# The layer norm between attention and MLP of layer 1: its statistics and norms placed elsewhere in the instruction streams

### What does this kernel compute?

```python
x = _layernorm(x + _L1_attn_ref(x, ...), axis=-1)   # 32 heads, softmax attention, output projection
x = _layernorm(x + _L1_ffn_ref(x, ...), axis=-1)    # dequantised weights, silu(x @ gate) * (x @ up) @ down

def _layernorm(x, axis=-1, eps=1e-05):
    m = jnp.mean(x, axis=axis, keepdims=True)
    v = jnp.var(x, axis=axis, keepdims=True)
    return (x - m) / jnp.sqrt(v + eps)
```

### What was edited?

In step 32 VectorE takes the statistics of tile `s` in slot `s`, one tile behind the additions, for tiles 0 to 6. In slot 3 it also aggregates tiles 0 to 3 and writes the norms of tiles 0 and 1. Behind the last step come the statistics of tile 7, the aggregates of tiles 4 to 7, and the norms of tiles 2 and 3. GpSimd takes only the root of the first half in the attention's block; that of the second half stands in the MLP's block, behind the scaling of the first gate weights. In the MLP's block VectorE has the low parts of tiles 0 to 3, then the norms of tiles 4 to 7, then the zeros of the down weights, and the low parts of tiles 4 to 7 last. ScalarE splits the first gate and up weights one tile earlier, and TensorE transposes four tiles, not five, ahead of the first product.

```diff
@@ attention, gpsimd
-            ln.pool_root(pool)
+            ln.pool_root(pool, (0,))
@@ attention, vector
                     if output(h, b, cur, rest, s):
                         add_output(*output(h, b, cur, rest, s))
+                    if peeled(h, HEADS) and s < NT - 1:
+                        statistics(s)
+                        if s == CH - 1:
+                            for t in range(CH):
+                                ln.aggregate(dve, t)
+                            for t in range(CH // 2):
+                                ln.vector_norm(dve, t)
+
+            def statistics(t):
+
+                dve.wait_ge(y_added, NT * (HEADS - 1) + t + 1)
+                ln.tile_stats(dve, t)
 
             steps(dve, step)
-            for t in range(NT):
-                dve.wait_ge(y_added, NT * (HEADS - 1) + t + 1)
-                ln.vector_stats(dve, t)
+            statistics(NT - 1)
+            for t in range(CH, NT):
+                ln.aggregate(dve, t)
+            for t in range(CH // 2, CH):
+                ln.vector_norm(dve, t)
@@ MLP, gpsimd
                 pool.tensor_tensor(deq[i][:, :], deq[i][:, :], raw_s[b][i], ALU.mult).then_inc(scaled, 1)
+                if isinstance(j, int) and j == 0 and i == GATE:
+                    ln_in.pool_root(pool, (1,))
                 pool.wait_ge(dq_hi, 3 * j + i + 1)
@@ MLP, scalar
             for t in range(NT):
                 ln_in.scalar_high(act, ln_banks, t)
-                if t in (CH - 1, CH):
-                    weight_high(0, 0, (GATE, UP)[t - CH + 1])
+                if t in (CH - 2, CH - 1):
+                    weight_high(0, 0, (GATE, UP)[t - CH + 2])
             weight_high(0, 0, DOWN)
@@ MLP, tensor
                     if half == 0:
-                        for t in (range(CH + 1), range(CH + 1, NT))[kind]:
+                        for t in (range(CH), range(CH, NT))[kind]:
                             ln_in.tensor_transpose(pe, ln_banks, t)
@@ MLP, vector
             subtract_zeros(0, 0, GATE)
-            ln_in.vector(dve, ln_banks, 0, 3)
+            ln_in.vector_low(dve, ln_banks, 0)
             subtract_zeros(0, 0, UP)
-            ln_in.vector(dve, ln_banks, 3)
+            for t in range(1, CH):
+                ln_in.vector_low(dve, ln_banks, t)
+            for t in range(CH, NT):
+                ln_in.vector_norm(dve, t)
             subtract_zeros(0, 0, DOWN)
+            for t in range(CH, NT):
+                ln_in.vector_low(dve, ln_banks, t)
             steps(dve, step)
```

More of the change, by code:

```diff
@@ L2024, in step @@
                                            ALU.add).then_inc(y_odd, 1)
-            for i in range(3):
-                dequantise(0, 0, i)
+            dequantise(0, 0, GATE)
+            dequantise(0, 0, UP)
+            dequantise(0, 0, DOWN)
             steps(pool, step)
```

### Where does the old version spend its time?

The page is one execution under the profiler, slowest core; times in us unless marked ns, Lnnn a source line. Parts: engine busy times, 40 slices in busy tenths (PEclk is TensorE's granted clock), DMA queues, the critical chain, the costliest instruction groups (busy, mean ns, idle before and its releaser), DMA issues. The chain is left out here.

```text
span 3009.8 us, 55475 instructions
## 1 busy us (share of the span) xinstructions
PE 2886.3 (96%) x15712; PEld 2506.9 (83%) x15712; DVE 2236.4 (74%) x3420; ACT 1590.8 (53%) x3145; POOL 1952.6 (65%) x1525
## 2 busy tenths in 40 slices
PE   7999999999999977999999999999999999986998
PEld 5888888888888857898899899989898989975886
DVE  6787887887887856777777777777777777775555
ACT  4444444444444423666666666666666666652221
POOL 7777777777777632666666666666656666655664
PEclk9999999999999999999999999999999999998999
DMA  4334334334334401665666656666666656555551
GB/s 123 116 107 122 101 106 122 101 106 122 101 106 122 123 25 51 198 209 193 204 203 200 204 194 202 196 204 204 196 203 197 204 191 207 194 193 181 151 144 41
DMA packets 310073, 464.10 MB, mean 154 GB/s; under 512 B 30464, under 2 KB 220928, under 8 KB 305792
## 3 DMA queue, kind: packets, MB, share of 16 engines
q1 hardware_dynamic: 272336, 328.37, 37.8%
q10 hardware_dynamic: 37680, 135.02, 11.3%
HBM read 293.41 MB, written 169.87 MB: 154 GB/s over the span
## 5 line engine op out<-in xcount | busy, mean ns | idle before, releaser
L1660 ACT ACTIVATE b_prob<-b_s_ps,b_shift 128x1024 f32<-128x1024 f32 x256 | 286.1, 1118 | 347.2 <-DVE b_shift L1810 339.5
L82 PE MATMUL b_pj_kq<-b_w_hi,xT_hi 128*128 128x384 f32 x1008 | 351.8, 349 | 26.4 <-DVE b_nat L1786 24.5
L83 PE MATMUL b_pj_kq<-b_w_lo,xT_hi 128*128 128x384 f32 x1008 | 343.0, 340 | 0.0
L84 PE MATMUL b_pj_kq<-b_w_hi,xT_lo 128*128 128x384 f32 x1008 | 342.7, 340 | 0.0
L1816 DVE STREAM_TRANSPOSE b_blocks<-b_prob 128x1024 f32<-128x1024 f32 x256 | 317.3, 1239 | 28.4 <-ACT b_prob L1660 27.8
L1567 POOL TENSOR_TENSOR b_rstd<-b_mean_sq,power 128x4 f32<-128x4 f32 x128 | 129.0, 1008 | 320.7 <-DVE b_mean_sq L1796 314.1
L1582 POOL TENSOR_TENSOR b_pT_lo<-b_pT_lo,b_pT_hi 128x1024 fp32r<-128x1024 f32 x128 | 305.0, 2405 | 19.4 <-ACT b_pT_hi L1649 19.4
L1582 POOL TENSOR_TENSOR pT_lo<-pT_lo,pT_hi 128x1024 fp32r<-128x1024 f32 x128 | 305.0, 2406 | 13.9 <-ACT pT_hi L1649 13.9
L1810 DVE TENSOR_REDUCE b_shift<-b_s_ps 128x1 f32<-128x1024 f32 x256 | 306.8, 1199 | 2.7 <-PE b_s_ps L84 2.7
L82 PEld LDWEIGHTS b_pj_kq<-b_w_hi,xT_hi 128*128 128x128 f32 x1008 | 190.4, 189 | 63.4 <-DVE b_nat L1786 48.1
L1341 POOL TENSOR_TENSOR b_w_lo<-b_w_raw,b_w_hi 128x512 fp32r<-128x512 f32 x96 | 124.1, 1294 | 152.0 <-ACT b_w_hi L1334 134.5
(11 more groups left out here) (345 smaller groups left out, 9382.6 us busy)
## 6 DMA issues: line engine op xcount, KB each, us to landing
bounce<-b_blocks ACTq DMA_DIRECT2D x256, 512.0 KB, 3.5
pT_lo<-bounce SPq DMA_DIRECT2D x512, 128.0 KB, 3.1
b_pT_lo<-bounce SPq DMA_DIRECT2D x512, 128.0 KB, 2.8
kv_bounce<-a_kv_blocks SPq DMA_DIRECT2D x128, 256.0 KB, 3.8
a_kv_raw<-kv_bounce SPq DMA_DIRECT2D x32, 1024.0 KB, 4.8
b_w_raw<-in_w SPq DMA_DIRECT2D x32, 768.0 KB, 5.1
b_w_raw<-in_w SPq DMA_DIRECT2D x95, 256.0 KB, 3.2
a_w_raw<-in_w SPq DMA_DIRECT2D x32, 256.0 KB, 3.1
```

Of the source, the lines that this page charges most:

```text
L82: pe.matmul(out, w_hi, x_hi, start=first, stop=False, skip_group_check=partial)
L83: pe.matmul(out, w_hi, x_lo, start=False, stop=False, skip_group_check=partial)
L84: return pe.matmul(out, w_lo, x_hi, start=False, stop=last, skip_group_check=partial)
L1660: act.activation(prob[t % 2][:, :], s_ps[t % 2][:, :], ACT.Exp, bias=shift[:, t:t + 1], accum_out=row_sum[:, t:t + 1]).then_inc(exp_done, 1)
```

### How fast was the old version?

| | |
|---|---|
| median of 3 runs | 3012.76 us (3007.79 to 3013.55) |
| the profiled execution | 3011.74 us, span 3009.8 us |
| PE busy | 2886.3 us, 96% |
| DVE busy | 2236.4 us, 74% |
| POOL busy | 1952.6 us, 65% |
| ACT busy | 1590.8 us, 53% |

### Faster or slower?

New time over old: 0.9968, so close to no change.

The changed kernel takes 3003.54 us (median of 8 runs, 3001.86 to 3007.52), the kernel before 3013.29 us (8 runs, 3007.79 to 3016.55). The ratio is 0.9968 with a 95% interval of 0.9958 to 0.9978, so the change saves 9.6 us (6.6 to 12.7). The profiled execution took 3004.29 us, with a span of 3002.2 us.

What follows compares the result with a forecast made beforehand. TensorE was taken to bound the kernel nearly everywhere except between attention's last addition and the MLP's first output tile. Savings of 4.2 and 4.7 us sum to 8.9, less 0.5 for new waits: 3004.4 us, range 3001.0 to 3008.5.

Steps and rivals of the forecast that it cites:

- First stretch: End of attention to the MLP's start: statistics taken tile by tile in VectorE's idle time save about 4.2 us.
- The early norms: Attention's last steps: two norms wait for GpSimd's root, end near 2735.4, just before VectorE's next needed work at 2735.61.
- Second stretch: MLP's first transpose to its first output tile: 28.0 us fall to 23.3 us, saving about 4.7 us.
- 0.5 us off for new waits between GpSimd and ScalarE: Whole forecast: 0.5 us deducted from the summed gain of 8.9 us for new waits between these two engines.
- The chain through the down weights: MLP's first block: down weights' zeros, subtracted only at 2761.73 behind all norms and low parts, delay the first output tile.
- Both gains stay: Behind the MLP's first output tile: TensorE is the limit, 16.53 busy of 16.60 us, so nothing saved earlier is lost.
- The slower way: Low clock through four further products, 2.3 us more each, and attention's last tiles held up 2 us: 3015 us.

### Why was the prediction right?

**The measured cause.** The change takes 9.6 us (6.6 to 12.7) off a kernel of 3013.29 us. It shortens two stretches in which TensorE waited on other engines, the norm between the blocks and the MLP's first block, and TensorE is busy 16.59 of 16.60 us behind them, so nothing is given back. The halves were run apart: with the attention's part alone the kernel took 3007.68 us (ratio 0.9985, 0.9976 to 0.9994), with the MLP's part alone 3008.36 us (0.9983, 0.9974 to 0.9992). These are 4.5 and 5.1 us (each give or take 2.7), and their sum is the 9.6 us of the whole. In the traces the attention's part alone shortens the stretch from GpSimd's last low parts to the MLP's first transpose, 15.62 us in place of 17.77, and hardly the next (27.62 in place of 27.99). The MLP's part alone shortens the stretch from there to the first output tile, 23.38 us in place of 27.99, and leaves the first at 17.78. What does it in the first stretch is that two statistics and two norms are left behind the last addition, where there were eight and four. In the second it is above all that VectorE prepares the first down weights ahead of its late low parts, which is worth 2.9 of the 4.4 us.

- *The forecast of 3004.4 us, range 3001.0 to 3008.5,* held: 3003.54 us. That it came so close is in part luck. The forecast counts on a gain of 8.4 us in the two stretches; in the two profiled executions they gave 2.56 + 4.44 = 7.0 us. The other 2.6 us of the measured 9.6 lie outside these stretches or between the profiled executions and the medians, within the interval of the measurement, and no trace here locates them.
- *First stretch, 4.2 us from the statistics taken in idle slots:* the mechanism was right. The profiled execution shows only 2.56 us, because TensorE's granted clock over the attention's last passes was 0.53 in it and 1.00 in the profiled execution before. I had not allowed for that. The step missed by 1.6 us in this trace. An estimate with the clock's share taken out, put together from one trace that had the full clock in the first part of the stretch and one that had it in the second, is 4.4 us.
- *The early norms would be held until GpSimd's root and still end in time:* right. I expected 0.2 us of slack; VectorE was idle for 1.44 us after them in the changed kernel, but only because TensorE, at the low clock, brought the last output pair late. At the full clock about 0.1 to 0.2 us would be left, by an estimate: the norms ended 6.70 us behind the start of GpSimd's last low parts (6.83 in another trace), and VectorE's next needed work came after 6.89 us where TensorE had the full clock. With all four norms put behind the last step, the part of the stretch behind that work took 0.92 us more. The time of that kernel, 3002.48 us against 3003.54, can't tell the two apart.
- *Second stretch, 28.0 us down to 23.3, 4.7 us:* it measured 23.55 in the changed kernel (4.4 us saved) and 23.38 with the MLP's part alone. Its terms: the first product after 5.5 us (5.44), the product at the low clock 4.6 us (4.60), four transposes 2 us (1.67), four products at the full clock 11.2 us (11.5). TensorE then had to wait 0.36 us for GpSimd, which I had said would arrive at about the same time. The 4.6 us were read from a window slightly longer than the product, which took 4.41 us in the kernel before; that the new one took 4.60 us, at a granted clock of 0.58 and not 0.61, is chance.
- *0.5 us off for new waits between GpSimd and ScalarE:* the trace shows the second stretch 0.25 us longer than the 23.3 us of the sum, with the 0.36 us of TensorE's wait for GpSimd in it. More of such waits it doesn't show.
- *The chain through the down weights:* right, and it is the larger part. With the zeros of the first down weights subtracted last, as before, the stretch took 26.44 us and the kernel 3008.39 us (0.9979, 0.9970 to 0.9988). So this one position holds 2.9 of the 4.4 us.
- *Both gains stay:* from the first output tile to the end pass 235.33 us before and 235.39 us after.
- *The slower way, the low clock lasting through the four products behind the first:* it did not happen. The granted clock was 1.00 from 2753.30 on in the changed kernel. Its other half, the early norms holding up the attention's last tiles by 2 us, did not come either. The low clock struck elsewhere, over the attention's last passes.

What stays open: how often the low clock falls on the attention's last passes. It did so in the three profiled executions with the early norms (mean granted clock 0.53 in the changed kernel, 0.54 with the attention's part alone, 0.88 with the down weights' zeros last), and in none of the three without them (the kernel before, the MLP's part alone, all four first norms behind the last step). In the changed kernel the clock was low from TensorE's instruction at 2732.80 on, while VectorE's first early norm began at 2733.75; in the other two the clock was low before that norm as well, by 1.0 and 3.4 us. So the norms did not bring it about there; but one profile of each kernel doesn't show how the early norms and the clock go together over many executions.

### What carries over to other kernels?

Where a matmul-bound kernel changes stages, ask which engine's stream ends the wait, and put into the idle slots of the stage before what needs no late input: a statistic per tile can follow its tile, only the last one has to wait. At the start of the next stage order each in-order stream by who is waiting on it. A one-instruction preparation (0.7 us) for an engine that works through a long serial chain goes ahead of work that TensorE will only need later; here its position alone was worth 2.9 us.

### What did the runs show of the hardware?

TensorE's granted clock in the same work differed between executions. Over the 21 matmul passes that end the attention it was 1.00 in three of them, 0.53, 0.54 and 0.88 in the others, and from the start of the first pass to the end of the last TensorE took 4.3 us at 1.00 and 6.5 us at 0.53 and 0.54. It had stood idle for about 2.0 us and then 0.6 us shortly before, in the three executions at 1.00 as in those at 0.53 and 0.54; in the one at 0.88 the clock was low right behind the first of these gaps, and the second did not arise. The Trainium skill's page "TensorE: Matmul & The Clock Gate" (Part 1, "What's actually happening") says that activity is judged in free-running windows, so that the point of change moves from run to run. The traces agree as far as they go: the same gaps were followed by the low clock in some executions and not in others.

VectorE's norms cost more while GpSimd works: the four norms of tiles 4 to 7 took 2.86 us in the MLP's block beside GpSimd's scaling and low part, and with all four first norms put behind the attention's last step, where GpSimd is idle, four norms took 1.91 us. GpSimd's low part of the up weights took 2.20 us in place of 1.27. It ran against the last of these norms and against the zeros of the down weights behind them; where those zeros came later, and only the norms were left beside it, it took 1.59 us. From the changed kernel's timeline:

```profile
2747.28 1.27 POOL L2018 TENSOR_TENSOR m_w_lo<-m_deq,m_w_hi 128x512 fp32r<-128x512 f32 x1 [1.02 <-ACT m_w_hi L2056]
...
2748.41 2.86 DVE L184 TENSOR_SCALAR x_nat<-x_nat,ln_mv,ln_rstd 128x512 f32<-128x512 f32 x4
...
2750.82 2.20 POOL L2018 TENSOR_TENSOR m_w_lo<-m_deq,m_w_hi 128x512 fp32r<-128x512 f32 x1 [0.74 <-ACT m_w_hi L2056]
2751.19 0.68 DVE L2138 TENSOR_TENSOR m_deq<-m_raw_w,m_raw_z 128x512 f32<-128x512 int32 x1
```

From the kernel with these zeros behind the low parts of tiles 4 to 7:

```profile
2753.04 1.59 POOL L2018 TENSOR_TENSOR m_w_lo<-m_deq,m_w_hi 128x512 fp32r<-128x512 f32 x1 [0.74 <-ACT m_w_hi L2056]
```

The Trainium skill's page "SBUF — State Buffer" ("Who interferes with whom") has VectorE and GpSimd share one pair of ports that only one of them holds at a time; the lengthening on both sides agrees with that. It cost nothing here: TensorE was in its first product until 2753.30, and GpSimd stood idle for 2.3 us before its low part of the down weights at 2756.60.
